# Values moved directly behind the scores in four late steps of a fused two-layer attention kernel

## The chip, the cores and the metric

The kernel runs on one core of a Trainium2 chip. The metric is the device time of one execution in microseconds (us). Three executions of the kernel before took 220.49, 220.57 and 221.66 us; the median is 220.57.

## The reference, cut to what matters

Sixteen batches of 128 tokens with 128 features pass two layers; all tensors are float32. There are 16 heads of 8 features.

```
# layer 0, for each of 16 batches
t   = layer_norm(x, g1, be1)
q, k, v = t @ Wq.T + bq, t @ Wk.T + bk, t @ Wv.T + bv
p   = softmax(q k^T / sqrt(8) + (1 - mask) * -1e9)      # per head, 128 x 128
x   = x + (p v) @ Wo.T + bo
x   = x + ctx @ Wg.T + bg
x   = x + relu(layer_norm(x, g2, be2) @ W1.T + b1) @ W2.T + b2

# layer 1, queries from x, keys and values from ctx
q   = x @ Wq1.T + bq1;  k, v = ctx @ Wk1.T + bk1, ctx @ Wv1.T + bv1
p   = softmax(q k^T / sqrt(8))
out = layer_norm((p v) @ Wo1.T + bo1 + x) * gamma + beta
```

## The kernel before

**Steps and units.** One step n handles one batch of one layer: steps 0 to 15 are layer 0, steps 16 to 31 are layer 1 (N = 32, LAST = 31). Two steps make a group G = n // 2, whose q, k and v are made together. The 16 heads of a step are four units r = 0 to 3 of four heads.

**One unit's path.** TensorE makes its scores (`scores`, L279: 32-row tiles, four units side by side, each in its own PSUM bank). VectorE copies them to SBUF and takes the maximum (`scores_max`, L967 or L969), GpSimd subtracts the maximum (`subtract`, L1293), TensorE transposes the four 128 x 128 blocks through an identity matrix (`turn`, L334, into banks E and D1 in the late steps), ScalarE takes the exponential into `p_sb` (`exps`, L717), and when all four units are there, TensorE multiplies with v (`values`, L304: 32 matmuls in 32-column tiles, into the left half of bank O). A column of ones behind each head's v gives the sums of the softmax.

**After the values.** Two ways exist. For the steps in TURNED (0 to 15, and 21, 23, 25, 27, 29, 31; `by_dve`), VectorE transposes the output, inverts the sums, normalises (L991) and transposes back (`turn_and_normalise`, L981 to L996). For the others (`by_pe`: 16 to 20 and the even ones from 22 to 30), ScalarE copies the output to `oT` (`o_out`, L723), TensorE transposes it (`o_turn`, L340), VectorE normalises (`normalise`, L1007, L1009), TensorE transposes back (`o_back`, L345) and ScalarE copies it into `aT` (`a_out`, L729). Output products follow (`attn_out`, L509 to L512), and further on a layer norm, whose inverse root is made on GpSimd (L1297, L1299).

**Order.** Each engine's work is written out by hand, step by step, and engines meet at semaphores. From step 21 (LATE) on each engine runs its `late_step(n)`. TensorE's holds: scores(n); o_back(n-3), where n-3 is `by_pe`, that is in odd n; turn(n-1,2) and turn(n-1,3); values(n-2); in odd steps `v_project` (L437), in even ones `qk` (L414, L415), the projections of a later group; o_turn(n-2) in even steps; turn(n,0) and turn(n,1); in odd steps attn_out. Step 30 has attn_out(13) instead of qk. ScalarE's holds a_out(n-3); exps(n-1,2) and exps(n-1,3); o_out(n-2) in even steps; the evacuation of the projections (`qk_out`, L791, L792, or `v_out`, L804); exps(n,0) and exps(n,1).

**Waits that matter here.** scores(n) waits until VectorE has read all scores of n-1. values(n-2) waits for the exponentials of n-2, for v, and, where n-3 is `by_dve`, for the normalisation of n-3 (s_on, L290), because both use bank O:

```
                if by_dve(n - 1) and n < LAST - 1:
                    pe.wait_ge(s_on, n)
```

turn(n,r) waits for subtract(n,r), and for the exponential that last read its bank: turn(n,0) for exps(n-1,2), turn(n,1) for exps(n-1,3). exps(n,r) waits for turn(n,r). The ring of `t_sb` holds six units, that of `p_sb` twelve.

Of the kernel before, what the change touches and what calls it, by code (L numbers as in the profile page):

```python
# [36 lines left out]
def build(nc, x, ctxT, mask, w, vecs, rows, out):  # L37
    with ExitStack() as es:
# [116 lines left out]
        by_dve = lambda n: n in TURNED  # L155
        by_pe = lambda n: any_batch(n) and not by_dve(n)
# [9 lines left out]
        def turn_bank(n, r):  # L166
            if r == 1:
                return D_ps[1] if in_d1(n, 1) else S_ps[1]
            if (n, r) == (0, 0):
                return D_ps[1]  # L170
            if r == 3:

                return S_ps[3] if n == LAST else D_ps[1] if in_d1(n, 3) else S_ps[0]
            return E_ps
# [83 lines left out]
        def _(pe):  # L258
            mm, transpose = nc.tensor.matmul, nc.tensor.transpose

            def scores(n):
                G, b = divmod(n, 2)
                par = G % 2
                if G == 0:

                    pe.wait_ge(s_k0_act, 2 if b == 0 else 2 + UH)
                    pe.wait_ge(s_k0_dve, 2)
                    pe.wait_ge(s_q0, b + 1)
                elif b == 0:
                    pe.wait_ge(s_kbd[par], placed(G))  # L270
                    pe.wait_ge(s_q, G)
                if n > 0:
                    pe.wait_ge(s_max, UN * n)
                    if turn_bank(n - 1, 1) is S_ps[1]:

                        pe.wait_ge(s_exp, UN * (n - 1) + 2)
                for r in range(UN):
                    tile = slice(32 * r, 32 * r + 32)
                    mm(S_ps[r][:].rearrange("p (h k) -> p h k", h=UH), q_sb[tile, par, half(b)], kbd[tile, par, :, half(b)],  # L279
                       start=True, stop=True).then_inc(s_S, 1)  # L280

            def values(n, halves=(0, 1)):
                G, b = divmod(n, 2)
                pe.wait_ge(s_exp, UN * n + 2 * halves[-1] + 2)
                if n >= LAST - 1:
                    pe.wait_ge(s_max, UN * LAST + n - LAST + 2)
                if b == 0:
                    pe.wait_ge(s_vaug, G + 1)
                if by_dve(n - 1) and n < LAST - 1:
                    pe.wait_ge(s_on, n)  # L290
                elif 0 < n < LAST - 1:
                    pe.wait_ge(s_aT, turned_by_pe(n - 1))
                if n == 0:

                    pe.wait_ge(s_bsum, 1)
                if 2 <= n <= NB:

                    pe.wait_ge(s_x2, (n - 2) // 2 + 1)
                for xx in halves:
                    for y in range(2):  # L300
                        for j in range(4):
                            r, i = divmod(8 * xx + 2 * j + y, UH)
                            pair = v_aug[:, G % RV, b, 4 * xx + j].rearrange("p y e -> p (y e)")
                            last = mm(out_bank(n)[VW * j:VW * (j + 1), half(xx)], pair[:, VW * y:VW * (y + 1)],  # L304
                                      p_sb[:, (UN * n + r) % RP, half(i)], start=(y == 0), stop=(y == 1))
                if halves[-1] == 1:
                    last.then_inc(s_V, 1)

            def turn(n, r):
                u = UN * n + r  # L310
                if u == UN * N - 1:
                    pe.wait_ge(s_sub_last, 1)
                else:
                    pe.wait_ge(s_sub, u + 1)
                if r == 0 and n > 0:
                    pe.wait_ge(s_exp, UN * n - 1)
                if r == 0 and n == 0:

                    pe.wait_ge(s_tT, 2)
                if r == 3 and n == LATE - 1:  # L320
                    pe.wait_ge(s_y, 1)
                if r == 1 and n == 0:
                    pe.wait_ge(s_exp, 1)
                elif r == 1 and in_d1(n, 1):
                    pe.wait_ge(s_exp, UN * n)
                if r == 2:
                    pe.wait_ge(s_exp, UN * n + 1)
                if r == 3 and n < LAST:
                    if in_d1(n, 3):
                        pe.wait_ge(s_exp, UN * n + 2)  # L330
                    else:
                        pe.wait_ge(s_max, UN * (n + 1) + 1)
                for i in range(UH):
                    last = transpose(turn_bank(n, r)[:, half(i)], t_sb[:, u % RT, i], ident[:])  # L334
                last.then_inc(s_turn, 1)

            def o_turn(n):
                pe.wait_ge(s_oT, turned_by_pe(n))
                for c in range(2):
                    last = transpose(out_bank(n)[:, half(c)], oT[:, half(c)], ident[:])  # L340
                last.then_inc(s_oturn, 1)

            def o_back(n):
                pe.wait_ge(s_on, n + 1)
                transpose(out_bank(n)[:, half(0)], o_n[:, :, :].rearrange("p h d -> p (h d)"), ident[:]).then_inc(s_oback, 1)  # L345
# [297 lines left out]
            def late_step(n):  # L643
                m, odd = divmod(n, 2)
                scores(n)
                if n > LATE and by_pe(n - 3):
                    o_back(n - 3)
                turn(n - 1, 2)
                turn(n - 1, 3)
                values(n - 2)  # L650
                if n == LAST:
                    turn(n, 0)
                    values(n - 1)
                    turn(n, 1)
                    return
                if odd:
                    if NORM_IN_O <= m - 4:
                        turn_xn2(m - 4)
                    v_project(m)
                elif any_group(m + 1):  # L660
                    qk(m + 1)
                if n == LAST - 1:
                    attn_out(NG - 3)
                if by_pe(n - 2):
                    o_turn(n - 2)
                turn(n, 0)
                turn(n, 1)
                if odd and SUM_IN_D0 <= m - 2:
                    attn_out(m - 2)
# [34 lines left out]
        def _(act):  # L704
# [7 lines left out]
            def exps(n, r):  # L712
                u = UN * n + r
                act.wait_ge(s_turn, u + 1)
                if u >= RP:
                    act.wait_ge(s_V, (u - RP) // UN + 1)
                A(p_sb[:, u % RP], turn_bank(n, r)[:], ACT.Exp).then_inc(s_exp, 1)  # L717

            def o_out(n):
                act.wait_ge(s_V, n + 1)  # L720
                if n == LAST - 1:
                    act.wait_ge(s_oturn, turned_by_pe(n) - 1)
                A(oT[:], out_bank(n)[:, 0:NT * VW], ACT.Copy).then_inc(s_oT, 1)  # L723

            def a_out(n):
                G, b = divmod(n, 2)
                act.wait_ge(s_oback, turned_by_pe(n))
                act.wait_ge(s_OP, G - 1)
                A(aT[:, G % 2, b], out_bank(n)[:, half(0)], ACT.Identity, bias=col(BV1)).then_inc(s_aT, 1)  # L729
# [30 lines left out]
            def xn2_out(G):  # L760
                act.wait_ge(s_R2, G + 1)
                if first_layer(G):
                    A(t2T[:], D_ps[1][:, 0:TG], ACT.Identity, bias=col(BE2), scale=col(G2)).then_inc(s_t2T, 1)
                else:
                    g = G - NG0
                    if g >= RY:
                        act.wait_ge(s_out[g % RY], 16 * (g // RY))
                    A(y_out[:, g % RY], norm_at(G), ACT.Identity, bias=col(BET), scale=col(GAM)).then_inc(s_y, 1)
# [136 lines left out]
            def late_step(n):  # L905
                m, odd = divmod(n, 2)
                if n > LATE and by_pe(n - 3):
                    a_out(n - 3)
                exps(n - 1, 2)
                exps(n - 1, 3)  # L910
                if n == LAST:
                    exps(n, 0)
                    o_out(n - 1)
                    exps(n, 1)
                    return
                if by_pe(n - 2):
                    o_out(n - 2)
                if odd:
                    if NORM_IN_O <= m - 4:
                        xn2_out(m - 4)  # L920
                    v_out(m)
                elif any_group(m + 1):
                    qk_out(m + 1)
                exps(n, 0)
                exps(n, 1)
                if not odd and NORM_IN_O <= m - 4:
                    norm_b(m - 4)
# [566 lines left out]
```

## Time and profile before

| | |
|---|---|
| median of three executions | 220.57 us |
| the profiled execution | 220.48 us |
| its span, first to last instruction | 218.7 us |
| TensorE matmul busy | 210.3 us, 96% |
| VectorE busy | 178.0 us, 81% |
| GpSimd busy | 176.7 us, 81% |
| ScalarE busy | 143.2 us, 65% |
| mean granted TensorE clock | 0.996 of full speed |

Busy times are sums over one profiled execution. A busy TensorE is not one at its peak: its matmuls are pipelined and overlap one another. Late steps 24 to 30 begin (scores) at 164.36, 169.62, 174.91, 180.17, 185.52, 190.78 and 196.13 us, step 31 at 201.42.

### The profile page before, as it was taken

The numbers are of one execution on the slowest core, as the hardware profiler recorded it, in microseconds if no ns is written. First come the engines' busy times: TensorE is split into PE (matmuls) and PEld (weight loads), VectorE is DVE, ScalarE is ACT, GpSimd is POOL, SyncE is SP. The second block draws the span as 40 slices with busy tenths as digits, with TensorE's granted clock in tenths as the row PEclk, the third lists the DMA queues.
The fourth block names the chain that finished last, engine by engine and source line by source line (L and its number), as shares of the span: only waits on it lengthen the run. The fifth ranks groups of instructions, "written<-read, shape, count | busy, mean of one in ns | idle before, by whom it ended". The sixth has DMA issues, their size and how long they took to land.

```text
span 218.7 us, 7315 instructions
## 1 busy us (share of the span) xinstructions
PE 210.3 (96%) x2348; PEld 163.2 (75%) x2348; DVE 178.0 (81%) x1306; ACT 143.2 (65%) x312; POOL 176.7 (81%) x228
## 2 busy tenths in 40 slices
PE   7899999999999999999999999999999999999972
PEld 6667777788778877887779777987777777677851
DVE  6899999789789786895859854786779898989973
ACT  6687566785768757765666557856665658574643
POOL 6799979999899888986887767767877979797940
PEclk9999999999999999999999999999999999999998
DMA  5605281000000000000000000000000101010003
GB/s 182 204 20 150 72 248 49 4 4 24 3 18 11 0 27 3 9 18 4 24 3 0 26 3 16 12 3 29 0 29 3 48 4 48 3 51 3 3 15 106
DMA packets 7814, 8.09 MB, mean 37 GB/s; under 512 B 1632, under 2 KB 7136, under 8 KB 7776
## 3 DMA queue, kind: packets, MB, share of 16 engines
q1 hardware_dynamic: 7344, 7.21, 10.4%
q10 hardware_dynamic: 432, 0.41, 0.6%
q8 instruction: 19, 0.31, 0.5%
q14 instruction: 19, 0.16, 0.2%
HBM read 4.60 MB, written 1.05 MB: 26 GB/s over the span
## 4 chain that ended last, share of the span: by engine, by line
PE 86%; POOL 4%; DVE 4%; ACT 2%; issue 2%; POOLq 1%
PE S L279 14%; PE O L304 13%; PE E L334 13%; PE S L334 7%; PE D L474 7%; PE D L334 5%; POOL t_sb L1293 3%; PE D L466 3%; PE D L457 3%; PE D L414 3%; PE D L415 3%; PE D L437 2%; PE S L542 2%; DVE t_sb L967 2%; PE O L507 1%
## 5 line engine op out<-in xcount | busy, mean ns | idle before, releaser
L1293 POOL TENSOR_TENSOR t_sb<-t_sb,mx 128x512 f32<-128x512 f32 x127 | 129.0, 1042 | 25.8 <-DVE t_sb L969 17.0
L969 DVE TENSOR_SCALAR_CACHE_REDUCE t_sb<-S 128x128 f32<-128x128 f32 x256 | 55.8, 286 | 14.4 <-PE S L279 14.4
L967 DVE CUSTOM_DVE_ANT_0 t_sb<-S,mb 128x128 f32<-128x128 f32 x256 | 56.1, 284 | 7.5 <-PE S L279 7.3
L717 ACT ACTIVATE p_sb<-E 128x512 f32<-128x512 f32 x63 | 37.7, 598 | 30.4 <-PE E L334 30.0
L334 PEld LDWEIGHTS E<-ident,t_sb 128*128 128x128 f32 x252 | 28.5, 141 | 17.1 <-POOL t_sb L1293 11.1
L334 PE MATMUL E<-ident,t_sb 128*128 128x128 f32 x252 | 39.2, 278 | 0.3
L279 PE MATMUL S<-kbd,q_sb 32*128 32x512 f32 x256 | 36.5, 639 | 0.7 <-ACT q_sb L780 0.7
L304 PE MATMUL O<-p_sb,v_aug 128*32 128x128 f32 x960 | 32.4, 276 | 0.2 <-ACT p_sb L717 0.2
L304 PEld LDWEIGHTS O<-p_sb,v_aug 128*32 128x32 f32 x960 | 24.4, 109 | 6.4 <-issue 3.3
L717 ACT ACTIVATE p_sb<-S 128x512 f32<-128x512 f32 x33 | 19.8, 599 | 9.4 <-PE S L334 9.4
L717 ACT ACTIVATE p_sb<-D 128x512 f32<-128x512 f32 x32 | 19.1, 596 | 6.4 <-PE D L334 6.4
L967 DVE DVE_READ_ACCUMULATOR2_ANT mx<- 128x1 f32 x256 | 21.3, 83 | 0.0
L969 DVE DVE_READ_ACCUMULATOR t_sb<-S 128x1 f32 x256 | 21.3, 83 | 0.0
L334 PE MATMUL S<-ident,t_sb 128*128 128x128 f32 x132 | 20.0, 274 | 0.0
L334 PE MATMUL D<-ident,t_sb 128*128 128x128 f32 x128 | 19.6, 275 | 0.0
L334 PEld LDWEIGHTS D<-ident,t_sb 128*128 128x128 f32 x128 | 14.7, 141 | 3.1 <-POOL t_sb L1293 1.5
L474 PE MATMUL D<-wT,hT 128*128 128x128 f32 x128 | 16.9, 275 | 0.0
L334 PEld LDWEIGHTS S<-ident,t_sb 128*128 128x128 f32 x132 | 15.3, 142 | 0.6 <-POOL t_sb L1293 0.2
L474 PEld LDWEIGHTS D<-wT,hT 128*128 128x128 f32 x128 | 15.6, 192 | 0.0
L279 PEld LDWEIGHTS S<-kbd,q_sb 32*128 32x128 f32 x256 | 10.1, 182 | 6.5 <-issue 5.0
L823 ACT ACTIVATE hT<-D,vec 128x256 f32<-128x256 f32 x32 | 13.5, 473 | 2.1 <-PE D L457 2.1
L981 DVE STREAM_TRANSPOSE O<-O 128x256 f32<-128x256 f32 x21 | 9.6, 459 | 3.6 <-PE O L304 3.4
(176 smaller groups left out, 343.6 us busy)
## 6 DMA issues: line engine op xcount, KB each, us to landing
kbd<-k_sb SPq DMA_DIRECT2D x60, 32.0 KB, 1.8
x_all<-in_x SPq DMA_DIRECT2D x8, 128.0 KB, 3.6
m_all<-in_mask SPq DMA_DIRECT2D x8, 128.0 KB, 3.5
cT<-in_ctxT SPq DMA_DIRECT2D x2, 512.0 KB, 5.3
out_dram<-y_out SPq DMA_DIRECT2D x6, 128.0 KB, 1.9
wT<-in_w SPq DMA_DIRECT2D x1, 512.0 KB, 5.3
rep<-in_rows ACTq DMA_DIRECT2D x1, 256.0 KB, 4.1
wT<-in_w SPq DMA_DIRECT2D x1, 256.0 KB, 5.4
```

The source lines that it names most:

```text
L279: mm(S_ps[r][:].rearrange("p (h k) -> p h k", h=UH), q_sb[tile, par, half(b)], kbd[tile, par, :, half(b)], start=True, stop=True).then_inc ...
L304: last = mm(out_bank(n)[VW * j:VW * (j + 1), half(xx)], pair[:, VW * y:VW * (y + 1)], p_sb[:, (UN * n + r) % RP, half(i)], start=(y == 0), ...
L334: last = transpose(turn_bank(n, r)[:, half(i)], t_sb[:, u % RT, i], ident[:])
L414: mm(D_ps[0][:, 0:TG], wk, src_k, start=True, stop=True)
L415: mm(D_ps[0][:, TG:2 * TG], wq, src_q, start=True, stop=True).then_inc(s_QK, 1)
L474: last = mm(D_ps[0][:, half(b)], hT[:, j, half(b)], W(W_2 + j), start=(j == 0), stop=(j == NJ - 1))
L717: A(p_sb[:, u % RP], turn_bank(n, r)[:], ACT.Exp).then_inc(s_exp, 1)
L823: last = A(hT[:, j0 + j], D_ps[bank][:, j * TG:(j + 1) * TG], ACT.Relu, bias=col(B1 + j0 + j))
L967: last = V.tensor_tensor_reduce(t, s, mb[:, n % RM], 1.0, -3.4e38, ALU.add, ALU.max, top)
L969: last = V.tensor_scalar(t, s, 1.0, None, ALU.mult, ALU.max, accum_out=top)
L981: V.transpose(o_t.rearrange("p (q x e) -> p q x e", q=4, x=2), out_bank(n)[:, 0:NT * VW].rearrange("p (x q e) -> p q x e", x=2, q=4)).then ...
L1293: G_.tensor_tensor(t, t, mx[:, u % RT].unsqueeze(2).to_broadcast([128, UH, S]), ALU.subtract).then_inc(s_sub, 1)
```

## The change

In even steps n for which n-3 is normalised by VectorE (24, 26, 28 and 30), TensorE runs values(n-2) directly behind scores(n), ahead of turn(n-1,2) and turn(n-1,3) (o_back(n-3) does not exist in these steps), and ScalarE runs o_out(n-2) ahead of exps(n-1,2) and exps(n-1,3). In step 22, n-3 is 19, so nothing changes; odd steps keep their order.

```diff
@@ tensor, late_step
                 scores(n)
+                front = not odd and by_dve(n - 3)
+                if front:
+
+                    values(n - 2)
                 if n > LATE and by_pe(n - 3):
                     o_back(n - 3)
                 turn(n - 1, 2)
                 turn(n - 1, 3)
-                values(n - 2)
+                if not front:
+                    values(n - 2)
@@ scalar, late_step
                     a_out(n - 3)
+                front = not odd and by_dve(n - 3)
+                if front:
+                    o_out(n - 2)
                 exps(n - 1, 2)
                 exps(n - 1, 3)
...
-                if by_pe(n - 2):
+                if by_pe(n - 2) and not front:
                     o_out(n - 2)
```

## Rows read from the trace of the kernel before

**Rows 1.** The page: its first line, and the chain of waits by engine

```profile
span 218.7 us, 7315 instructions
...
PE 86%; POOL 4%; DVE 4%; ACT 2%; issue 2%; POOLq 1%
```

**Rows 2.** Chain of waits, step 24 on: start us, length us, engine, tile, line

```profile
164.43 1.07 PE S L279 x8
165.50 0.59 PE E L334 x4
166.09 0.44 PE D L334 x4
166.53 1.01 PE O L304 x32
167.54 0.63 PE D L414 x2
168.16 0.43 PE D L415 x2
...
168.82 0.44 PE E L334 x4
...
169.69 1.07 PE S L279 x8
170.76 0.26 PE O L345
```

**Rows 3.** Waits of weight loads, 164 to 208 us: total us, times, longest us

```profile
PEld E L334 <- POOL t_sb L1293: 3.3, 5, 0.8
PEld O L345 <- issue: 2.3, 3, 0.8
```

**Rows 4.** Chain of waits, steps 30 and 31

```profile
199.31 0.42 PE D L509 x2
199.72 0.22 PE D L510 x2
...
202.56 0.26 PE O L345
...
204.70 0.64 PE E L334 x4
...
208.03 1.22 PE S L304 x32
```

**Rows 5.** GpSimd in order of time: start us, length us, instruction, count, idle before

```profile
166.53 4.04 POOL L1293 TENSOR_TENSOR t_sb<-t_sb,mx 128x512 f32<-128x512 f32 x4 [1.26 <-DVE t_sb L969]
...
171.79 4.04 POOL L1293 TENSOR_TENSOR t_sb<-t_sb,mx 128x512 f32<-128x512 f32 x4 [0.24 <-DVE t_sb L969]
...
203.59 1.04 POOL L1293 TENSOR_TENSOR t_sb<-t_sb,mx 128x512 f32<-128x512 f32 x1 [0.27 <-DVE t_sb L969]
```

**Rows 6.** VectorE in order of time, before scores of step 26 end

```profile
174.95 0.29 DVE L991 TENSOR_TENSOR o_n<-O,rden 128x128 f32<-128x128 f32 x1
```

**Rows 7.** Weight loads in order of time, behind the scores of step 26

```profile
175.98 0.42 PEld L334 LDWEIGHTS E<-ident,t_sb 128*128 128x128 f32 x4 [0.76 <-POOL t_sb L1293]
```

**Rows 8.** ScalarE in order of time, step 24

```profile
166.12 0.60 ACT L717 ACTIVATE p_sb<-E 128x512 f32<-128x512 f32 x1 [1.51 <-PE E L334]
166.62 0.59 ACT L717 ACTIVATE p_sb<-D 128x512 f32<-128x512 f32 x1
167.60 0.38 ACT L723 ACTIVATE oT<-O 128x256 f32<-128x256 f32 x1 [0.39 <-PE O L304]
```

**Rows 9.** TensorE in order of time, turn(24,0)

```profile
168.65 0.60 PE L334 MATMUL E<-ident,t_sb 128*128 128x128 f32 x4
```

**Rows 10.** Waits of VectorE, 164 to 208 us

```profile
DVE t_sb L969 <- PE S L279: 2.0, 4, 0.6
```

**Rows 11.** VectorE in order of time, first maxima of steps 29 and 31

```profile
191.94 0.29 DVE L969 TENSOR_SCALAR_CACHE_REDUCE t_sb<-S 128x128 f32<-128x128 f32 x1 [0.62 <-PE S L279]
...
202.58 0.29 DVE L969 TENSOR_SCALAR_CACHE_REDUCE t_sb<-S 128x128 f32<-128x128 f32 x1
```

## The prediction

> **What bounds the kernel now.** I went from the engine shares to the chain of waits, and from there to single engines' order of time. The span is 218.7 us and TensorE makes up 86% of the chain that ended last [rows 1]. In the stretch that the change touches the chain has no other engine in it: step 24 reads scores 1.07, two groups of transposes 0.59 and 0.44, values 1.01, the q/k projection 0.63 and 0.43, and so on without a hole until the next step [rows 2]. The reader should see that equal work has unequal prices there. Four transposes cost 0.44 us when transposes stand before them (168.82) and 0.59 when scores do (165.50). Two projection matmuls cost 0.43 behind their own kind and 0.63 behind values. The same holds where one transpose follows scores (170.76: 0.26 for one whose fellows take 0.11, a quarter of 0.44). So TensorE pays 0.15 to 0.20 us each time it goes from one tile shape to another: scores use 32-row tiles, values 32-column tiles, everything else the full array. That, and not a late operand, is what the change can win.
>
> The waits view invites another reading. It puts idle time of the weight loads down to GpSimd's subtraction, 3.3 us in five places with 0.8 the longest [rows 3]. Its second line is the answer: in three odd steps the same 0.8 us in front of a transpose is put down to nothing at all ("issue"). This is the weight loader waiting for the scores' matmuls to finish, in every late step, whoever follows. No GpSimd result is late at the place that the change moves.
>
> **The change on TensorE.** It applies in steps 24, 26, 28 and 30 (n even, n-3 among 21, 23, 25, 27). No instruction is added or removed. The 32 matmuls of values(n-2) move past turn(n-1,2) and turn(n-1,3). The shape sequence was row tiles, full, column tiles, full; it becomes row tiles, column tiles, full.
> - Before, from the end of scores to the end of the first projection pair: 0.59 + 0.44 + 1.01 + 0.63 = 2.67 us [rows 2].
> - After: X for values directly behind scores, then four transposes behind values, four more at 0.44, and a projection pair behind transposes at 0.43. Transposes behind values stand in the late steps once: 0.64 at 204.70, turn(31,0). The subtraction that it needs ends only at 203.59 + 1.04 = 204.63, just ahead of it [rows 4, 5], so I put 0.05 of the 0.64 down to that wait and take 0.59, the price behind scores; without the wait's share the gain would be 0.05 less a step.
> - So the gain per step is 2.67 - (X + 0.59 + 0.44 + 0.43) = 1.21 - X.
>
> X is not in the trace. Values behind transposes take 1.01, changeover included (166.53) [rows 2]. From below, X could be 1.01 less a whole changeover of 0.15, 0.86. From above, the dearest values of the trace are the 1.22 at 208.03, with a wait for an exponential between their halves [rows 4]. I take 1.01, the row nearest in kind: gain 0.20 us per step, ends -0.01 and 0.35. Step 30 has no projection; there output products (L509) lose the same surcharge, 0.42 against 0.22 for a pair of their kind [rows 4], so 0.20 again.
>
> The Trainium skill, "TensorEngine Tiling (Array Packing)", Key Properties, says that changing the tiling mode, not merely the tile, drains TensorE. By that rule a step goes from four drains to three, so it points the same way, and it would give a gain even if X held a full changeover; the surcharges of 0.15 to 0.20 behind a change of shape, and none within one, agree with it.
>
> **The wait that comes to the front.** values(n-2) waits for the normalisation of n-3 (L991) on VectorE, and now both turns are queued behind it. In step 26 L991 ends at 174.95 + 0.29 = 175.24, and the first weight load behind scores can begin at 175.98 anyway [rows 6, 7]: 0.74 us to spare. The other waits of values (exponentials of n-2, its v tiles) are a step old. VectorE's distance to this point is counted from the scores of the odd step, and TensorE's odd step is not changed, so the 0.74 stays.
>
> **ScalarE.** o_out(n-2) goes ahead of exps(n-1,2) and (n-1,3). In step 24 ScalarE was idle for 1.51 us before these exponentials [rows 8]. After: values end at 165.50 + 1.01 = 166.51, the evacuation runs 166.57 to 166.95, the first turn ends about 167.10, its exponential runs 167.16 to 167.76 and the second until about 168.26 (they follow one another by 0.50 us). turn(24,0) needs the first of these at 168.65 - 0.20 = 168.45 [rows 9], turn(24,1) the second one group of 0.44 later, at 168.89: 0.69 and 0.63 us to spare. The evacuation of q and k comes 0.20 earlier with its matmuls. The reorder thus costs ScalarE nothing; the evacuation takes idle time at 166.57 instead of at 167.60 [rows 8]. If the cover failed, each microsecond of lateness past 0.63 would delay the turns one for one.
>
> The Trainium skill, "TensorE: Matmul & The Clock Gate", in its opening table, says that ScalarE takes its queue strictly in order. It speaks against this change: the exponentials cannot pass an evacuation that waits for values. Taken alone it would make them begin at 166.95 at the earliest against 166.12 before; but their input is not there before 167.10, so the sum stays as it is.
>
> **GpSimd and SyncE.** Nothing of theirs moves, but a shorter even step uses up GpSimd's slack. It subtracts for step 24 from 166.53 for 4.04 us, makes an inverse root, and is idle for 0.24, from 171.55 to subtract(25,0) at 171.79 [rows 5]; the pattern stands twice more, in steps 27 and 29. Of 0.24, 0.20 will be used. The gain of steps 24, 26 and 28 gets through with 0.04 left. SyncE's copies of k follow ScalarE's evacuation of it and come 0.20 earlier too.
>
> **How much reaches the end.** VectorE waits for scores only four times after 164 us, 2.0 us in all, the last time before 191.94, step 29 [rows 10, 11]. From there it works without a pause through steps 29 and 30, and begins step 31's maxima at 202.58, when the scores have only just come (the chain has them end at 202.56 [rows 4]). GpSimd's subtract(31,0) and turn(31,0) hang on that. So what TensorE saves in steps 24, 26 and 28 moves VectorE's whole remainder, as scores(29) come earlier; what it saves in step 30 only turns the wait of 0.05 before turn(31,0) into 0.25. Sum: 3 x 0.20 = 0.60 us, not 4 x 0.20.
>
> The profiled execution took 220.48 us, 1.8 more than its span, for starting and ending, which don't change. 220.48 - 0.60 = 219.88. The median of the runs shown is 220.57, so 0.09 higher; on it the forecast is 219.97. I say 219.9.
>
> **Rivals.**
> - All 0.80 arrives (VectorE slips earlier elsewhere): 219.7. For it: the tie at step 31 is close. Against: VectorE has no idle time at all behind 191.94. Chance 0.06.
> - Nothing arrives. Either X is at its upper end 1.22, or GpSimd's 0.24 is not compressible and caps the gain at 0.04 a step (0.12 in all): 220.4. For it: X was never seen, and 0.04 is thin. Against: GpSimd's subtractions run back to back without gaps within 4.04 us. Chance 0.17.
> - GpSimd's waits are real and values fill them: 4 x 0.76 = 3.0 us, 217.5. Against: the odd steps [rows 3]. Chance 0.05.
> - Slower: the wait for L991 decides. Place: the head of TensorE's queue in even steps. Point: when L991 ends more than 0.74 us later than now against scores. Price: one for one in four steps; to cost 1.1 us net of the gain, L991 would have to come (1.1 + 0.6)/4 + 0.74 = 1.17 us later, giving 221.6 and more. For it: everything behind it stands still. Against: VectorE's work ahead of L991 is unchanged. With the like on ScalarE's side (0.63): chance 0.10.
> - Forecast 0.60 gained, 219.9: chance 0.62.
>
> A measurement of this kernel can tell about 0.5% (1.1 us) from no change. The forecast, the first two rivals and a mild form of the slower one lie within that; allowing for scatter of the median, faster 0.12, same 0.78, slower 0.10. Range 219.2 to 220.9: it holds the ends of X for three steps (1.05 gained or 0.03 lost) and some scatter.
>
> **What would show it.** In the chain after: values 1.01 directly behind scores, turns 0.59 then 0.44, the projection pair 0.43; even steps of about 5.1 us between scores where they were 5.3 (164.43 to 169.69 [rows 2]), odd ones as before; ScalarE's evacuation between scores and exponentials; GpSimd's idle before odd steps down to about 0.04; a wait of 0.25 before turn(31,0). Values of over 1.2 us behind scores, or a weight load released by L991, would prove it wrong.

## The result, and the profile after

The changed kernel takes 220.07 us in the median of 18 executions (219.78 to 220.51), the kernel before 220.94 us (220.49 to 221.66, also 18). The ratio is 0.9965 with a 95% interval of 0.9956 to 0.9973, so 0.77 us less, between 0.60 and 0.97 (the two medians lie 0.87 us apart). That is clear of zero and inside the 0.5% that the prediction called no change. The profiled execution took 219.91 us, with a span of 218.1.

In the changed kernel's line numbers `exps` is L722, `o_out` L728, the maxima L977, the statistics L1022 and L1026, the subtraction L1301; TensorE's `values` and `turn` keep L304 and L334. The chain of waits of the changed kernel, step 24 (start us, length us, what), answers to [rows 2]:

```profile
164.55 1.07 PE S L279 x8
165.62 1.01 PE O L304 x32
166.63 0.59 PE E L334 x4
167.22 0.44 PE D L334 x4
167.65 0.43 PE D L414 x2
168.09 0.43 PE D L415 x2
168.52 0.22 PE O L340 x2
168.74 0.44 PE E L334 x4
169.18 0.44 PE D L334 x4
169.61 1.07 PE S L279 x8
```

Values behind scores cost 1.01 us, what they cost behind transposes. The surcharge of 0.15 moved to the turn behind values, and the projection's 0.63 became 0.43. From scores to scores it is 169.61 - 164.55 = 5.06 us where it was 169.69 - 164.43 = 5.26 [rows 2]. Steps 26 and 28 read the same; step 30 went from 5.29 to 5.09. The odd steps kept 5.30 and 5.35.

ScalarE in order of time, step 24 of the changed kernel (idle time before and its releaser in brackets), answers to [rows 8]:

```profile
166.70 0.39 ACT L728 ACTIVATE oT<-O 128x256 f32<-128x256 f32 x1 [1.96 <-PE O L304]
167.26 0.60 ACT L722 ACTIVATE p_sb<-E 128x512 f32<-128x512 f32 x1 [0.17 <-PE E L334]
167.75 0.59 ACT L722 ACTIVATE p_sb<-D 128x512 f32<-128x512 f32 x1
```

The evacuation is over before the first turn is; ScalarE even waits 0.17 us between the two. GpSimd in order of time around the start of step 25 answers to [rows 5]:

```profile
170.95 0.71 POOL L1307 TENSOR_TENSOR rstd<-ve,expo 128x2 f32<-128x2 f32 x1
171.71 1.04 POOL L1301 TENSOR_TENSOR t_sb<-t_sb,mx 128x512 f32<-128x512 f32 x1
```

The idle time of 0.24 in front of this subtraction is down to 171.71 - 171.66 = 0.05.

The waits of weight loads from 164 to 208 us (total, times, longest) answer to [rows 3]:

```profile
PEld O L304 <- ACT p_sb L722: 3.0, 4, 0.8
PEld O L345 <- issue: 2.3, 3, 0.8
...
PEld E L334 <- POOL t_sb L1301: 0.3, 1, 0.3
```

The first line is the lesson of this view. The 0.76 us in front of the first load behind scores has stayed, four times; the 3.3 us of [rows 3] were these 3.0 and 0.3 in front of turn(31,0), which is the last line here. Before it was put down to GpSimd's subtraction; now that values come first it is put down to an exponential which belongs to step n-2 and was ready long ago. The idle time belongs to the place, behind scores, and the name to whatever the next instruction happened to wait for. L991 of the kernel before (now L999) is not named anywhere.

For the runs below I use, beside the timed ratio, two lengths that leave out the kernel's early part: the mean step from scores to scores in the even steps, and the time from the first matmul of scores(24) to the first of turn(31,0), both from TensorE's order of time, where every start is rounded to 0.01 us. The executions of the kernel before that a ratio compares with were timed beside the kernel of that row.

| kernel | steps 24, 26, 28 | step 30 | scores(24) to turn(31,0) | ratio to before, 95% interval |
|---|---|---|---|---|
| before | 5.26 | 5.29 | 40.32 | |
| changed | 5.06 | 5.09 | 39.63 | 0.9965 (0.9956 to 0.9973) |
| TensorE alone | 5.43 | 5.43 | 40.99 | 1.0034 (1.0017 to 1.0050) |
| ScalarE alone | 5.31 | 5.31 | 40.50 | 1.0000 (0.9984 to 1.0016) |
| values split | 5.35 | 5.38 | 40.70 | 1.0019 (1.0004 to 1.0034) |
| not in 30 | 5.06 | 5.29 | 39.73 | 0.9970 (0.9958 to 0.9982) |
| only in 30 | 5.25 | 5.09 | 40.22 | 0.9990 (0.9977 to 1.0003) |
| statistics late | 5.07 | 5.10 | 39.54 | 0.9982 (0.9969 to 0.9995) |
| two copies | 5.06 | 5.09 | 39.63 | 0.9964 (0.9949 to 0.9979) |
| four copies | 5.12 | 5.11 | 39.79 | 0.9976 (0.9963 to 0.9990) |
| changed, again | 5.07 | 5.09 | 39.63 | 0.9958 (0.9942 to 0.9973) |
| tail filled | 5.06 | 5.09 | 39.63 | 0.9960 (0.9946 to 0.9975) |

### The profile page after: what moved, and what is told of

The parts are those of the page before. It is cut to its first block, busy times and chain, and to the rows that moved or that the text cites. A ratio compares the mean times of both kernels' runs of the same rounds, so it can differ in the third digit from the quotient of the medians.

```text
span 218.1 us, 7315 instructions
## 1 busy us (share of the span) xinstructions
PE 209.9 (96%) x2348; PEld 163.4 (75%) x2348; DVE 177.9 (82%) x1306; ACT 143.1 (66%) x312; POOL 176.4 (81%) x228
## 4 chain that ended last, share of the span: by engine, by line
PE 83%; DVE 6%; POOL 5%; issue 2%; ACT 2%; POOLq 1%
PE S L279 14%; PE E L334 12%; PE O L304 12%; PE S L334 7%; PE D L474 7%; PE D L334 5%; POOL t_sb L1301 4%; PE D L466 3%; PE D L457 3%; PE D L414 3%; PE D L415 3%; PE S L542 2%; PE D L437 2%; DVE t_sb L977 2%; DVE t_sb L975 2%
## 5 line engine op out<-in xcount | busy, mean ns | idle before, releaser
L1301 POOL TENSOR_TENSOR t_sb<-t_sb,mx 128x512 f32<-128x512 f32 x127 | 128.9, 1040 | 25.3 <-DVE t_sb L977 16.3
L977 DVE TENSOR_SCALAR_CACHE_REDUCE t_sb<-S 128x128 f32<-128x128 f32 x256 | 55.8, 286 | 13.8 <-PE S L279 13.8
L722 ACT ACTIVATE p_sb<-E 128x512 f32<-128x512 f32 x63 | 37.6, 597 | 24.9 <-PE E L334 24.4
L334 PEld LDWEIGHTS E<-ident,t_sb 128*128 128x128 f32 x252 | 28.5, 141 | 15.0 <-POOL t_sb L1301 8.1
L334 PE MATMUL E<-ident,t_sb 128*128 128x128 f32 x252 | 39.2, 278 | 0.3
L304 PE MATMUL O<-p_sb,v_aug 128*32 128x128 f32 x960 | 32.4, 276 | 0.2 <-ACT p_sb L722 0.2
L304 PEld LDWEIGHTS O<-p_sb,v_aug 128*32 128x32 f32 x960 | 24.4, 109 | 8.8 <-ACT p_sb L722 6.0
L722 ACT ACTIVATE p_sb<-S 128x512 f32<-128x512 f32 x33 | 19.8, 599 | 9.4 <-PE S L334 9.4
L722 ACT ACTIVATE p_sb<-D 128x512 f32<-128x512 f32 x32 | 19.1, 596 | 6.5 <-PE D L334 6.5
L977 DVE DVE_READ_ACCUMULATOR t_sb<-S 128x1 f32 x256 | 21.3, 83 | 0.0
L334 PE MATMUL S<-ident,t_sb 128*128 128x128 f32 x132 | 20.0, 274 | 0.0
L334 PE MATMUL D<-ident,t_sb 128*128 128x128 f32 x128 | 19.6, 275 | 0.0
L334 PEld LDWEIGHTS D<-ident,t_sb 128*128 128x128 f32 x128 | 14.7, 141 | 3.1 <-POOL t_sb L1301 1.5
L334 PEld LDWEIGHTS S<-ident,t_sb 128*128 128x128 f32 x132 | 15.3, 142 | 0.5 <-POOL t_sb L1301 0.2
```

The lines of the kernel that those rows point to most:

```text
L977: last = V.tensor_scalar(t, s, 1.0, None, ALU.mult, ALU.max, accum_out=top)
L1301: G_.tensor_tensor(t, t, mx[:, u % RT].unsqueeze(2).to_broadcast([128, UH, S]), ALU.subtract).then_inc(s_sub, 1)
```

## The experiments

Theory: the gain is one change of tile shape less per step, 0.195 us. Rival: values fill a hole in which TensorE had waited for GpSimd.

**TensorE's half alone**

```diff
 # scalar, late_step of the changed kernel
-                front = not odd and by_dve(n - 3)
-                if front:
-                    o_out(n - 2)
                 exps(n - 1, 2)
                 exps(n - 1, 3)
...
-                if by_pe(n - 2) and not front:
+                if by_pe(n - 2):
                     o_out(n - 2)
```

> TensorE's half of the change alone: values directly behind scores in steps 24, 26, 28, 30; ScalarE keeps the evacuation behind both exponentials. Theory (four shape changes become three, 0.195 us a step): the saving per step stands, but the two exponentials now end about 1.1 us later (near 168.3 in step 24), the evacuation behind them ends near 168.65, and o_turn(n-2), which TensorE reaches near 168.2, waits about 0.4 us. Net +0.2 us in each of steps 24, 26 and 28 and less in step 30: 0.6 to 0.9 us slower than before, 1.4 to 1.6 us slower than the whole change. Rival (values fill a hole in which TensorE waited for GpSimd's subtraction, and ScalarE's order is free): as fast as the whole change, 0.7 to 0.8 us under before.

Measured: 0.34% slower than before, 0.75 us. The chain of waits of this kernel, step 24:

```profile
166.16 1.01 PE O L304 x32
167.17 0.60 PE E L334 x4
...
168.29 0.59 ACT p_sb L722
168.88 0.28 ACT oT L728
169.17 0.04 issue
169.21 0.44 PE O L340 x2
```

The chain leaves TensorE here: second exponential, evacuation, and only then o_turn, which takes 0.44 with its wait where it took 0.22. Its waits view has the line

```profile
PEld O L340 <- ACT oT L728: 2.0, 4, 0.6
```

once for each changed step. The saving of 0.195 is there and 0.37 is lost on top. So the move on ScalarE, which brings nothing by itself (next run), decides the sign of the whole change.

**ScalarE's half alone**

```diff
 # tensor, late_step of the changed kernel
-                front = not odd and by_dve(n - 3)
-                if front:
-
-                    values(n - 2)
...
-                if not front:
-                    values(n - 2)
+                values(n - 2)
```

> ScalarE's half alone: the evacuation of values(n-2) ahead of both exponentials in steps 24, 26, 28, 30, TensorE in the old order. Theory: the evacuation ends near 167.98 in step 24, the exponentials near 168.55 and 169.04, just when turn(24,0) at 168.65 and turn(24,1) at 169.09 ask for their banks: no change within 0.2 us, even steps of 5.26 to 5.30 us as before. Rival (the evacuation's earlier place is what brings the gain): 0.7 us under before.

Measured: no difference in the timed runs, whose interval allows 0.35 us either way. In the trace an even step takes 0.05 us more in steps 24, 26 and 28 and 0.02 in step 30, 0.18 up to turn(31,0); in step 24 the 0.05 stands in turn(24,1) (0.49 us where it took 0.44), which waits for the later exponential. The rival, that the evacuation's earlier place brings the gain, falls.

**Values cut in two around the first turn**

```diff
 # tensor
-                    values(n - 2)
+                    values(n - 2, (0,))
...
                 turn(n - 1, 2)
+                if front:
+                    values(n - 2, (1,))
 # scalar
-                if front:
-                    o_out(n - 2)
                 exps(n - 1, 2)
+                if front:
+                    o_out(n - 2)
```

> The changed kernel with values(n-2) cut in two in steps 24, 26, 28, 30: first half directly behind scores, second half between turn(n-1,2) and turn(n-1,3), and the evacuation between the two exponentials. Same matmuls, two more changes of tile shape per step (full to columns and back). Theory: each such pair costs 0.12 + 0.15 = 0.27 us, so the four steps are 1.07 us longer than in the changed kernel, 0.2 to 0.3 us over before; even steps near 5.33 us. Rival (a hole behind the scores is filled with values): the hole is still filled, so the gain of 0.7 us under before stays.

Measured: 0.19% slower than before (0.42 us; 0.38 us by the trace), and 0.29 us a step slower than the changed kernel. The chain of waits of this kernel, step 24:

```profile
164.56 1.07 PE S L279 x8
165.63 0.57 PE O L304 x16
166.21 0.59 PE E L334 x4
166.80 0.58 PE O L304 x16
167.37 0.59 PE D L334 x4
167.96 0.43 PE D L414 x2
```

The place behind scores is filled with values as in the changed kernel, and the gain is gone. Both turns cost 0.59 now, and the two halves of values 1.15 together where the whole cost 1.01. The price is paid where the shape changes: the rival of the filled hole falls.

**Steps 24 to 28 alone, and step 30 alone**

```diff
-                front = not odd and by_dve(n - 3)
+                front = not odd and by_dve(n - 3) and n < LAST - 1     # first kernel
+                front = not odd and by_dve(n - 3) and n == LAST - 1    # second kernel
```

(on TensorE and on ScalarE)

> The change in steps 24, 26 and 28 only. Theory: 3 x 0.195 = 0.585 us under before, and turn(31,0) at 0.585 earlier counted from the first scores; about 0.1 us slower than the full change. Rival (step 30 brings nothing, as the prediction's sum had it): the same time as the full change, and turn(31,0) of the full change no earlier than here.

> The change in step 30 only. Theory after the first result (VectorE's instructions overlap by about 0.1 us, so it was ready for scores(31) about 0.1 us before they came): step 30 takes 0.195 us less, turn(31,0) comes 0.10 us earlier, wait before it grows to about 0.15 us; 0.1 us under before. The prediction's sum had 0.00 here. Rival (the whole 0.195 arrives): turn(31,0) 0.195 us earlier.

Measured up to turn(31,0): 0.59 us from the three steps, 0.10 from step 30, together the 0.69 of the whole change. The timed ratios can't tell 0.1 us: the first kernel's interval holds the whole change's ratio, the second's holds no change at all. The split between the steps rests on the traces alone. In the kernel changed in step 30 only, the chain of waits before turn(31,0) runs over VectorE and GpSimd:

```profile
202.93 0.15 DVE mv L1026
203.08 0.24 DVE t_sb L977 x3
...
203.98 1.05 POOL t_sb L1301
205.03 0.05 issue
205.07 0.66 PE E L334 x4
```

so of step 30's 0.195 us TensorE waits away about half in front of turn(31,0).

**Statistics of group 13 later**

```diff
 # vector, on the changed kernel
-                if n == LAST - 1:
-                    stats_of_x2(NG - 3)
...
             subtract_last()
+            stats_of_x2(NG - 3)
             turn_and_normalise(LAST - 2)
```

> The changed kernel with VectorE's layer-norm statistics of group 13 moved from the end of step 30 to behind the last subtraction. Theory (after the change VectorE, not TensorE, holds scores_max(31,0)): the first maximum of step 31 now follows the scores with the usual delay, turn(31,0) comes 0.09 us earlier than in the changed kernel; in the tail the 0.75 us of statistics delay VectorE's normalisations of 29 and 30, which costs between 0 and 0.3 us at the end. In sum between 0.1 us faster and 0.2 us slower than the changed kernel. Rival (TensorE still sets step 31): turn(31,0) does not move.

Measured: turn(31,0) comes 0.09 us earlier than in the changed kernel, as expected, since VectorE now waits for the scores again (VectorE in order of time):

```profile
201.32 0.29 DVE L1017 TENSOR_TENSOR o_n<-O,rden 128x128 f32<-128x128 f32 x1
202.09 0.29 DVE L977 TENSOR_SCALAR_CACHE_REDUCE t_sb<-S 128x128 f32<-128x128 f32 x1 [0.48 <-PE S L279]
```

But as a whole it was 0.4 us slower than the changed kernel by the two ratios, more than I had allowed. In its profile it takes 14.7 us from turn(31,0) to the end instead of 14.0, and two things share that. Up to the first of the last transposes (L394) it is 9.89 us instead of 9.55: these 0.34 us are the price of the statistics, 0.25 net of the 0.09 gained. Behind it is 4.81 us instead of 4.44, at half the clock, which the last section takes up. The chain of waits of its tail shows the statistics in front of VectorE's normalisations and TensorE behind these:

```profile
206.28 0.41 DVE stats L1022 x2
...
208.67 0.30 DVE o_n L1017
208.98 0.05 issue
209.02 0.33 PE S L345
```

So who holds step 31 is shown, and this cure costs more than it brings. Whether the later statistics also bring the clock down earlier is not shown: 8 of its 12 executions have a mean clock of 0.992 or less.

**Spare copies ahead of the evacuation**

```diff
 # scalar, on the changed kernel
                 if front:
-                    o_out(n - 2)
+                    o_out(n - 2, 1)      # two copies in all; 3 for four copies
...
                 act.wait_ge(s_V, n + 1)
+                for k in range(copies_ahead):
+                    A(spare[:, 3 * ((n - 22) // 2) + k], out_bank(n)[:, 0:NT * VW], ACT.Copy)
```

> The changed kernel with one spare copy of the output bank ahead of the evacuation on ScalarE in steps 24, 26, 28, 30 (its result is not used). Theory: the exponentials come about 0.2 us later, inside the margin of 0.63 us: as fast as the changed kernel. Rival (ScalarE has no margin left there): 0.2 us a step, 0.8 us slower.

> The changed kernel with three spare copies of the output bank put ahead of the evacuation on ScalarE in steps 24, 26, 28, 30 (their results are not used). Each takes about 0.36 us of ScalarE, so the exponentials of units 2 and 3 come up to 1.1 us later, less what ScalarE idled before (the evacuation ends at 167.09, the first exponential begins at 167.26): 0.9 us later. Theory with the margins of the prediction (0.69 and 0.63 us before turn(n,0) and turn(n,1)): TensorE waits 0.2 to 0.3 us in each of the four steps, 0.8 to 1.1 us slower than the changed kernel. Rival (the exponentials are not needed before the next step): as fast as the changed kernel.

Measured: two copies cost nothing, as expected. Four copies cost 0.05 us a step, not 0.2 to 0.3. ScalarE in order of time shows why:

```profile
166.57 0.94 ACT L728 ACTIVATE spare<-O 128x256 f32<-128x256 f32 x3 [1.96 <-PE O L305]
167.38 0.41 ACT L731 ACTIVATE oT<-O 128x256 f32<-128x256 f32 x1
167.64 0.63 ACT L723 ACTIVATE p_sb<-E 128x512 f32<-128x512 f32 x1
168.12 0.65 ACT L723 ACTIVATE p_sb<-D 128x512 f32<-128x512 f32 x1
```

Three spare copies take 167.38 - 166.57 = 0.81, so 0.27 each and not 0.36: activations queued behind one another begin before the last one ends. The second exponential ends at 168.77 here; in the changed kernel it ended at 168.34, with scores(24) 0.12 later on the profile's clock, so it is 0.55 later in the step and costs 0.05 (turn(24,1) takes 0.49 us where it took 0.44). ScalarE's margin is therefore about 0.5 us. The prediction had 0.63.

**The clock at the end**

The changed kernel's profile was odd at its end, too. Its last stretches, against those of the kernel before (the columns are span, then busy us and count of TensorE, weight loads, VectorE, ScalarE and GpSimd, granted clock, DMA share, GB/s); the changed kernel:

```profile
214.00:216.00 2.00, 0.66 (x3) 0.32 (x3) 0.73 (x2) 1.15 (x3) 0.00 (x0) 0.61 0.21 71
216.00:218.10 2.10, 0.00 (x0) 0.00 (x0) 0.00 (x0) 0.00 (x0) 0.00 (x0) 0.50 0.37 120
```

Before, the same two stretches had 1.00 and 0.68. The clock goes from its high level (2.4 GHz) to half of it (1.2 GHz) earlier, and among the 18 runs of the changed kernel those with a mean clock under 0.992 took 220.28 us on average and the others 220.04. I filled TensorE's idle times there:

```diff
 # tensor, after the last step of the changed kernel
                 turn_xn2(NG - 5)
+                fill(6)          # transposes of the identity into a free quarter of bank E
                 turn_xn2(NG - 4)
+                fill(6)
                 turn_xn2(NG - 3)
+                fill(3)
                 turn_last(0)
```

> The changed kernel as it is, timed beside the next one: 0.6 to 0.9 us under before.

> The changed kernel with 15 transposes of the identity into an unused part of bank E put into TensorE's idle times of the last 4 us (6, 6 and 3, each 0.11 us at the high clock, gaps of 0.9, 0.9 and 0.55 us). Nothing that the output needs is changed. Theory: in the changed kernel's profile TensorE's granted clock is 0.61 from 214 to 216 us because TensorE does little from 210.8 on, and the 18 runs of the changed kernel with a mean clock under 0.992 took 0.24 us more than the others; with the gaps filled the mean clock of a run is 0.995 to 0.999 and the median 0.1 to 0.3 us under the changed kernel. Rival (the clock's fall at the end only accompanies the time, or the fillers delay the last transposes): the same time or up to 0.2 us slower.

Measured side by side, six executions each: 219.97 us for the changed kernel (219.79 to 220.60, mean clocks of 0.992 to 0.996) and 220.00 with the fillers (219.78 to 220.67, mean clocks of 0.996 to 1.00). So the clock was held up and the median did not follow. That does not settle the theory: medians of six executions that scatter by 0.8 to 0.9 us can't tell the 0.1 to 0.3 us that it promised. The two profiles say where nothing could be won: both have the last transposes at 0.33, 0.33 and 0.44 us, as the changed kernel's clock there was still at its high level (1.00 from 214.10 to 215.10) and fell only behind them (0.53 from 215.10 to 216.00). Where the clock falls ahead of these transposes it does cost time, as two other profiles in the last section show; whether fillers help in such an execution stays open.

## Why the prediction was right, and where it was not

- **What bounds the stretch.** Right: TensorE without a hole, its surcharges by neighbour. The split of values shows that the surcharge belongs to the change of shape.
- **X, the unseen price.** Taken as 1.01, measured 1.01. Turns behind values: 0.59 taken, 0.59 measured. Gain per step 0.20 taken, 0.195 measured (the mean over the four steps). That X came out exact is in part luck: it was chosen as the nearest row between 0.86 and 1.22, not derived. The runs show that values cost the same straight behind row tiles as behind the full array, and not why.
- **The wait for L991.** It never holds values up, as said: no weight load of the changed kernel from 164 to 208 us is put down to it. So the slower rival did not occur.
- **GpSimd's cover.** 0.04 us were to be left of 0.24; 0.05 were left.
- **ScalarE.** The move costs nothing beside TensorE's, as said: the even steps are as short as TensorE's sum makes them. Without it the kernel is 40.99 - 39.63 = 1.36 us slower up to turn(31,0). The prediction told what the move costs, and not what its absence would. Its margin was put at 0.63 and measured at about 0.5.
- **How much reaches the end.** This step failed in its size. The prediction said that VectorE works without a pause from step 29 on and begins step 31's maxima when the scores have only just come, so that step 30 adds nothing. It adds 0.10 us. VectorE's order of time in the changed kernel shows the error:

```profile
201.87 0.25 DVE L1026 BATCH_NORM_AGGREGATE mv<-stats 128x2 f32<-128x6 f32 x2
202.03 0.26 DVE L977 TENSOR_SCALAR_CACHE_REDUCE t_sb<-S 128x128 f32<-128x128 f32 x1
```

The first maximum begins at 202.03 although the aggregates before it end only at 202.12, so an instruction of VectorE can start some 0.1 us before its predecessor's recorded end. What held the maximum in the kernel before was the scores, though the records of both touch it (the aggregates before it ended at 202.59): it began 202.58 - 201.42 = 1.16 us behind the start of the scores [rows 11], and with the statistics moved away, where VectorE plainly waits, it is 202.09 - 200.94 = 1.15. In the changed kernel it is 202.03 - 200.75 = 1.28: there VectorE's own work holds it. VectorE had about 0.1 us to spare, and so much of step 30's saving gets through. turn(31,0) begins 3.36 us behind the start of scores(31) where it began 3.26 behind it, so the wait before it rose by 0.10, from 0.05 to 0.15 and not to 0.25.

With this term the sum is 3 x 0.195 + 0.10 = 0.69 us, and the trace has 40.32 - 39.63 = 0.69 up to turn(31,0). The timed 0.77 is 0.08 more, which lies within its interval and was not followed. The forecast of 0.60 lay at the lower end of the measured 0.60 to 0.97; the range 219.2 to 220.9 and the call of no change by 0.5% held. The absolute time of 219.9 against 220.07 is closer than it deserves: it started from 220.57, the median of three executions, where eighteen have 220.94. From there the same sum would have said 220.34; a low start and a gain put too small made up for each other in part.

## What to carry to other kernels

Count the changes of tile shape on a TensorE that never waits, and put work of two small shapes side by side so that one change serves both: each cost 0.1 to 0.2 us here. Before such a move, follow the operand that the moved work hands on: without ScalarE's evacuation moved along, the same reorder was 0.34% slower. Read an idle time's releaser with its neighbours: the same 0.76 us changed its name from GpSimd to ScalarE when only the order changed.

## What the runs showed that I had not expected

**Scatter from one copy.** Step 21, which no kernel here changes, lasts 5.05 or 5.06 us from scores to scores in six of the twelve profiles, 5.11 in one and 5.24 to 5.41 in the other five. In the latter, as in this chain of waits of the kernel with the filled tail, scores(22) wait for SyncE's last copy of the k blocks:

```profile
149.02 0.48 ACT k_sb L802
...
150.66 0.59 SPq L211
151.26 0.43 issue
151.69 2.81 DMA kbd<-k_sb
154.49 0.04 issue
154.54 1.14 PE S L279 x8
```

From the evacuation of k to the landing it is some 5.5 us, with four issues of 0.46 to 0.60 one after another, and that does not always fit ahead of scores(22). The 0.2 to 0.35 us that this adds in some executions are up to half of the change's gain, and make up part of what separates executions of one kernel. More lies further up: step 20 begins anywhere from 142.36 to 143.05 us in the twelve profiles, which I did not follow. An earlier copy for that one group was not tried.

**Overlap within an engine.** On ScalarE and VectorE records of neighbours overlap by about 0.1 us, so a margin read from one instruction's end to the next one's start is wrong by that much: four evacuations in a row cost 0.27 us each where a single record says 0.38.

**The clock.** In the kernel changed in step 30 only, the clock was at half already (0.51 from 214.60 to 215.90) when the last transposes ran, and they took 0.47, 0.48 and 0.64 us (TensorE in order of time) where the changed kernel had 0.33, 0.33 and 0.44 in its second profile:

```profile
214.63 0.47 PE L394 MATMUL E<-ident,xn 128*128 128x128 f32 x1 [0.41 <-DVE xn L1106]
214.94 0.48 PE L394 MATMUL S<-ident,xn 128*128 128x128 f32 x1
215.21 0.64 PE L388 MATMUL D<-ident,xn 128*128 128x128 f32 x2
```

The kernel with the later statistics shows the same (0.50 from 214.05 to 215.33; 0.48, 0.48 and 0.63 us). From the first of these transposes to the end the two took 4.87 and 4.81 us, where the kernel before took 4.45 and the changed one 4.44: half the clock costs about 0.4 us there. In the other ten profiles the transposes were not slowed, but for 0.47 us instead of 0.44 in the last pair of the changed kernel's first.

This is no small matter for the kernel before. Of its 35 executions timed beside the kernel changed in step 30 only, the 14 with a mean clock of 0.992 or less took 221.35 us on average and the 19 with 0.994 or more took 220.67. The 0.4 us above would be a good part of these 0.7, but no profile of such an execution of the kernel before is at hand, and the rest is not followed.
